# Feed-forward of a decoder layer: finer waits of the down projection, and the order h half, y, h half

**Profiler page.** One profiled execution on the slowest core, in us unless ns is written; L12 is line 12 of the kernel. 1 busy time (PEld: TensorE's weight loads), 2 busy tenths in 40 slices (PEclk: granted clock), 3 DMA queues, 4 the chain that ended last, 5 costly groups with the idle time before them and its releaser, 6 DMA issues. The chain is left out here.

```text
span 1442.9 us, 30108 instructions
## 1 busy us (share of the span) xinstructions
PE 1375.4 (95%) x9786; PEld 1082.1 (75%) x9786; DVE 1023.6 (71%) x2975; ACT 814.2 (56%) x2099; POOL 499.5 (35%) x802
## 2 busy tenths in 40 slices
PE   6899999999999998879999999999996999999998
PEld 5788888888888886479999999999984444444443
DVE  5566776667766664367777767776764899889995
ACT  3577677666777676343443344434431666666665
POOL 5677777777777775110000000010000111111110
PEclk9899999999999998989999999999998999999998
DMA  7667666666666768178756655566425311221111
GB/s 217 159 151 179 168 176 170 171 169 171 171 170 171 179 163 215 39 214 211 221 182 201 209 187 177 189 221 194 158 94 172 121 65 65 73 80 65 65 65 44
DMA packets 110380, 220.44 MB, mean 153 GB/s; under 512 B 12833, under 2 KB 44049, under 8 KB 110321
## 3 DMA queue, kind: packets, MB, share of 16 engines
q1 hardware_dynamic: 110320, 219.70, 53.5%
HBM read 132.61 MB, written 28.31 MB: 112 GB/s over the span
## 5 line engine op out<-in xcount | busy, mean ns | idle before, releaser
L372 ACT ACTIVATE sa_probs<-sa_scores,sa_neg_max 112x224 f32<-112x224 f32 x256 | 116.2, 454 | 63.8 <-DVE sa_neg_max L503 63.8
L503 DVE CUSTOM_DVE_ANT_0 sa_scores<-sa_scores,sa_mask 112x224 f32<-112x224 f32 (+1 forms) x512 | 151.5, 366 | 0.3
L288 POOL TENSOR_TENSOR sa_probs<-sa_probs,sa_rsums 112x896 f32<-112x896 f32 x64 | 107.5, 1680 | 98.7 <-DVE sa_rsums L509 98.7
L43 POOL TENSOR_TENSOR rs_tmp<-mean_var,newton 112x2 f32<-112x2 f32 x32 | 6.3, 196 | 388.7 <-DVE mean_var L1220 383.3
L1625 ACT ACTIVATE ff_gate<-ff_gate_psum,ff_scale_gate 128x512 f32<-128x512 f32 x112 | 74.3, 688 | 99.4 <-PE ff_gate_psum L1824 92.1
L513 DVE COPY sa_probs_t<-sa_turned 112x336 f32<-112x336 f32 x128 | 64.3, 502 | 89.0 <-PE sa_turned L690 89.0
L1824 PE MATMUL ff_gate_psum<-ff_gate_w,ff_y_t 128*128 128x512 bf16 x448 | 116.2, 382 | 5.3 <-DMA ff_up_w<-w_ternary 5.3
L1830 PE MATMUL ff_up_psum<-ff_up_w,ff_y_t 128*128 128x512 bf16 x448 | 115.9, 381 | 0.0
L43 POOL TENSOR_TENSOR tile_tmp<-tile_mean_var,tile_newton 128x1 f32<-128x1 f32 x28 | 5.3, 189 | 316.7 <-DVE tile_mean_var L1670 258.1
L1850 PE MATMUL ff_down_psum<-ff_down_w,ff_h_t 128*128 128x512 bf16 x448 | 104.0, 386 | 3.9 <-ACT ff_h_t L1635 1.7
L1346 PE MATMUL ca_bank<-ca_pt_hi,ca_ctx_hi 125*128 125x224 f32 x384 | 106.3, 277 | 1.5 <-DVE ca_pt_lo L1265 1.5
(11 more groups left out here) (181 smaller groups left out, 4237.0 us busy)
## 6 DMA issues: line engine op xcount, KB each, us to landing
sa_stacked<-sa_parts SPq DMA_DIRECT2D x512, 112.0 KB, 2.2
ca_ctx_t_raw<-in_context_t SPq DMA_DIRECT2D x32, 750.0 KB, 7.8
ca_ctx_raw<-in_context SPq DMA_DIRECT2D x32, 750.0 KB
sa_w_raw<-in_w_pieces SPq DMA_DIRECT2D x16, 768.0 KB, 5.2
ca_w_piece<-in_w_pieces SPq DMA_DIRECT2D x16, 768.0 KB, 5.0
x_in<-in_x SPq DMA_DIRECT2D x16, 448.0 KB, 4.0
sa_x_res<-in_x SPq DMA_DIRECT2D x16, 448.0 KB, 4.7
x<-sa_x_out SPq DMA_DIRECT2D x16, 448.0 KB, 5.7
```

The costliest lines, as they stand in the source:

```text
L288: nc.gpsimd.tensor_tensor(probs[gp][:, :, 0:2 * T], probs[gp][:, :, 0:2 * T], late, ALU.mult)
L372: nc.scalar.activation(probs[gp][:, h, 0:2 * T], scores[0:T, h, 0:2 * T], ACT.Exp, scale=-1.0, bias=neg_max[gp][:, G + h:G + h + 1], accum ...
L503: last = nc.vector.tensor_tensor_reduce(block, block, rows, -1.0, -MASKED, ALU.add, ALU.min, neg_max[gp][:, n:n + 1])
```

**Timings so far.**

| what | value |
|---|---|
| median of 3 runs | 1444.72 us (1444.43 to 1445.41) |
| the profiled execution's own time, its span | 1444.74 us, 1442.9 us |
| TensorE, VectorE, ScalarE busy over the span | 95%, 71%, 56% |
| feed-forward, first and last gate projection's start in the steady loop shown below | 1270.28 us, next tile 1281.62 us |
| from 1240 to 1300 us: TensorE, VectorE, ScalarE busy | 59.51, 54.14, 41.69 us |
| granted TensorE clock from 1240 to 1300 us | 1.00 |
| VectorE's waits at `h_q` for ScalarE's `h_round`, from 1040 us | 11.4 us in 26 waits |
| ScalarE's waits at `gate` for TensorE's `gate_psum`, from 1040 us | 92.1 us in 28 waits |
| mean of a subtraction of an h half, of a maximum of 512 columns | 0.69 us, 0.68 us (one tile of the timeline) |

**Task.**

```python
def _act_quant(x):
    scale = 127.0 / jnp.clip(jnp.max(jnp.abs(x), axis=-1, keepdims=True), 1e-05)
    xq = jnp.clip(jnp.round(x * scale), -128.0, 127.0) / scale
    return x + jax.lax.stop_gradient(xq - x)

def _bitlinear(x, w):
    return jnp.einsum('bsi,oi->bso', _act_quant(x), _weight_quant(w))
...
gate = jax.nn.silu(_bitlinear(x, w_gate))
up = _bitlinear(x, w_up)
return _bitlinear(gate * up, w_down)
...
x = x + _L0_ffn_ref(_layernorm(x, axis=-1), ...)
```

**Modification.** On ScalarE, VectorE and TensorE the work on y of tile i + 1 now stands between the two halves of h of tile i - 1. On VectorE the maximum of the first chunk stands between the first half of h and y. In the down projection the single wait for both halves of `h_t` becomes one wait for each half, ahead of its eight matmuls.

```diff
@@ scalar: body
                 if here:
                     silu(i, p, 0)
+                if before:
+                    round_h(i - 1, 1 - p, 0)
                 if ahead:
                     round_y(i + 1)
                 if before:
-                    round_h(i - 1, 1 - p, 0)
                     round_h(i - 1, 1 - p, 1)
@@ vector: body
                 if here:
                     inner(i, p, 0)
+                if before:
+                    quantise_h(i - 1, 0)
+                if here:
+                    largest(i, p, 0)
                 if ahead:
                     quantise_y(i + 1)
-                if here:
-                    largest(i, p, 0)
-                if before:
-                    quantise_h(i - 1, 0)
+                if before:
                     quantise_h(i - 1, 1)
                 if here:
                     inner(i, p, 1)
@@ tensor: down
-                pe.wait_ge(h_t_ready, 2 * i + 2)
                 for k in range(FC):
+                    if k % 8 == 0:
+                        pe.wait_ge(h_t_ready, 2 * i + k // 8 + 1)
                     last = mm(down_psum[:], h_t[:, k, :], down_w[:, k, :], start=(k == 0), stop=(k == FC - 1))
                 last.then_inc(down_filled, 1)
@@ tensor: body
                     turn_h(i - 1, 0)
+                if ahead:
+                    turn_y(i + 1)
+                if before:
                     turn_h(i - 1, 1)
-                if ahead:
-                    turn_y(i + 1)
                 if here:
                     gate_up(i, p, 3)
```

More of the change, by code:

```diff
@@ L1860, in body @@
                     turn_h(i - 1, 0)
-                    turn_h(i - 1, 1)
                 if ahead:
                     turn_y(i + 1)
+                if before:
+                    turn_h(i - 1, 1)
                 if here:
```

**After the run.** The kernel needs nearly the same time, 0.47% less.

| what | before | after |
|---|---|---|
| median (lowest to highest of 7 runs each) | 1445.41 us (1443.02 to 1446.73) | 1437.95 us (1435.60 to 1440.94) |
| ratio after to before, 95% interval | | 0.9953 [0.9939, 0.9966] |
| the profiled execution's own time, its span | 1444.74 us, 1442.9 us | 1437.95 us, 1436.2 us |
| mean distance of the starts of two down projections, 25 distances | 11.35 us | 11.20 us |
| the last down projection's length | 6.45 us | 3.61 us |

A forecast was written before the change was run, and what follows sets the result against it. TensorE was taken to set the feed-forward's time, busy 59.5 of 60 us; 0.34 us a tile in about 26 tiles (8.9 us) plus about 1.0 us in the last tile made about 9.9 us, so 1435.0 us, between 1433.0 and 1439.5.

The forecast's parts named there:

- the down projection waits 0.23 us a tile for both casts of `h_t`: Down projection of each feed-forward tile: the first cast is enough to start, so the finer wait gains 0.23 us a tile.
- the y transposes fill TensorE's wait in the turn of h's second half: TensorE waited 0.18 us there for VectorE's subtraction; two transposes of y placed ahead of the turn gain 0.11 us a tile.
- 0.34 us in about 26 tiles: Steady feed-forward tiles: the gains of 0.23 us and 0.11 us together, in about 26 tiles, make 8.9 us.
- its wait of 0.23 us ahead of the first product of a tile: VectorE at a tile's start: this wait nearly disappears, so part of the 0.34 us may come back as a VectorE wait.
- the last tile gains about 1.0 us: Last tile's down projection: it waited 1.51 us for the casts, and half of them, about 1.0 us, goes.
- The strongest way to a slower kernel: VectorE, held by the first half's rounding, reaches the second half's subtraction 0.68 us later; kernel takes 1455.4 us; slower: chance 0.04.

**Why the prediction was right in direction and range, and its gain nearly half too large.**

The prediction was 1435.0 us (1433.0 to 1439.5), a gain of 9.9 us; measured were 1437.95 us and a ratio of 0.9953 [0.9939, 0.9966], 6.8 us. The main cause of the gain is the finer wait of the down projection: with it alone the kernel took 1441.34 us, 0.9971 [0.9957, 0.9985] of the time before, with the new orders alone 1445.33 us, 1.0000 [0.9987, 1.0012]. The main cause why it is smaller than forecast is a new limit: the load of the tile after next, issued behind the residual and the store, arrives too late once the tiles are shorter. With that load issued ahead of the store the changed kernel took 1434.36 us, and its tiles the 11.0 us that were forecast.

Point by point:

1. Forecast: the down projection waits 0.23 us a tile for both casts of `h_t`, and the first is enough. Right: after the change it starts 0.86 us after the last up projection, without a wait, and the second cast never stopped it. With the finer waits alone the shortest tiles took 11.10 us, 0.25 us less than the 11.35 us of before.
2. Forecast: the y transposes fill TensorE's wait in the turn of h's second half, another 0.11 us. Right only together with the first. With the orders alone a tile still took 11.35 us, because the down projection's start was set by ScalarE's casts, and what was won ahead of it became a longer wait in front of it. The prediction treated as two separate waits what was one path: gate projection, eight pieces on ScalarE without a pause (6.61 us in either order), down projection. Together they were worth what the sum says: the first tiles after the change took 10.99 us, 0.36 us less (0.34 us forecast).
3. Forecast: 0.34 us in about 26 tiles, 8.9 us (the product is 8.8 us). This is the step that failed: not every tile kept the 0.34 us. The tiles took 10.99 us only at first and then between 10.99 and 11.42 us, 11.20 us on average: 3.75 us gained in 25 distances. VectorE's statistics waited 18.1 us in 24 tiles for the load of x. With that load issued ahead of the store, and nothing else changed, the wait vanished and 24 of the 25 distances were 10.99 or 11.00 us (together 274.96 us instead of 279.92 us); the same early load in the kernel before changed nothing (1446.46 us, 1.0002 of before).
4. Forecast: VectorE keeps the gain from being larger, as its wait of 0.23 us ahead of the first product of a tile nearly disappears, and part may come back as a wait on VectorE. The kind was right and the place wrong: part did come back on VectorE, but as a wait for a transfer, and the sum had no price for it. VectorE's own work fits into 10.99 us, as the run with the early load shows. The prediction read the waits that the trace lists. This one wasn't listed before, as it was not yet a wait: the load was issued 2.81 us ahead of the statistics in one tile and 3.07 us in the next, and took 2.8 us at the median. The Trainium skill, page "DMA: Bandwidth & Descriptors", section "Anatomy of one DMA — SWDGE (gpsimd) path", gives, for transfers that GpSimd issues, a fixed part of about 2.0 us and the bytes at 436 GB/s; for 256 KB that makes 2.6 us as an estimate. The two traces, whose loads SyncE issues, come close to it, with medians of 2.8 us before and 2.7 us after.
5. Forecast: the last tile gains about 1.0 us, by its down projection waiting for half of the casts. Its start came 0.92 us earlier, which is right. In the profiled executions the last down projection also fell from 6.45 to 3.61 us, which wasn't forecast. It is no steady part of the change: over the traces of the eight kernels, one each, it took 6.45, 5.01, 6.46 and 3.61 us with the coarse wait, and 3.61, 3.61, 5.30 and 5.27 us with the finer one.
6. The strongest way to a slower kernel, VectorE reaching the second half's subtraction later by a maximum of 512 columns, did not occur: with the new orders alone, and with the early load, VectorE still waited there for ScalarE's roundings (46 waits, 0.3 and 0.2 us at most), so it was not the late one.

That the range held was in part luck. In the profiled pair the end gained 4.28 us instead of 1.0 us, and this came in for part of what the tiles lacked (3.75 instead of 8.9 us). Of the 4.28 us at most 1.44 us are shown to belong to the change (the distances ahead of the last two down projections); with the 3.75 us of the tiles that makes 5.2 us at most. The other 2.84 us are the last down projection's length. Without them the profiled execution would have come to 1440.8 us, as an estimate, beyond the range's end of 1439.5 us.

**What to carry to other kernels.**

When an engine that fills the whole period gets faster, look beyond the listed waits for what was only just in time: take each transfer in the loop, from the event that allows its issue to the instruction that reads it, and set the landing time against the distance. Two idle stretches on one engine may be one path: shortening the first is worth nothing while what ends the second doesn't move, so change the second one first, or both together. A prefetch should be issued ahead of a store that waits for a late result on the same queue; here this was worth about 0.2 us a tile once the tiles were shorter, and nothing before.

**What the runs showed that was not expected.**

The granted clock of TensorE at the end of the kernel is not the same in all traces. In the kernel before it stood at 1.00 while the last transposes ran, and at 0.50, the 1.2 GHz level, through most of the last down projection, after TensorE had done two groups of short transposes between idle stretches of 1.54, 0.21 and 1.51 us (windows: PE, PEld, VectorE, ScalarE and GpSimd busy with counts, then the granted clock, the transfers' share and GB/s):

```profile
1430.00:1432.00 2.00, 0.79 (x8) 0.45 (x8) 1.15 (x2) 1.34 (x3) 0.00 (x0) 1.00 0.34 131
1432.50:1438.00 5.50, 4.89 (x12) 1.75 (x13) 0.00 (x0) 0.47 (x1) 0.00 (x0) 0.50 0.00 0
```

In the changed kernel it stayed at 1.00 through it:

```profile
1428.00:1432.00 4.00, 3.24 (x18) 1.56 (x19) 0.39 (x1) 1.93 (x2) 0.00 (x0) 1.00 0.12 46
1432.00:1436.00 4.00, 0.77 (x4) 0.16 (x2) 0.75 (x1) 0.00 (x0) 0.00 (x0) 1.00 0.17 66
```

It also stayed at 1.00 through the last down projection in two variants of the changed kernel: with the load of x issued ahead of the store, and with the single wait for both casts put back in the last tile alone. It fell in the other four kernels that were traced. The three that kept it are those with both parts of the change in the steady tiles, but each is one trace, and why the clock fell in the others stays open. It is worth up to 2.84 us here, as much as two fifths of the whole gain.

The second thing is that SyncE's issues alternate: in the changed kernel the load of the residual's rows came 1.03 us after the store in one tile (1182.48 and 1183.51 us) and 0.56 us in the next (1194.06 and 1194.62 us), and the tiles alternate likewise between about 11.0 and 11.4 us in the second half of the stage. The loop over pairs of tiles turns round once in two tiles; that this is the reason was not tried. The kernel before has the same alternation of issues (1.03 and 0.56 us), and there the distances were 11.32 to 11.35 us throughout.
